# Attention: products with the values held back in the matmul order, a deeper probability ring, and reworked borders between phases

**Profiler page.** How to read it: one execution, slowest core, us unless ns; L and a number is a source line. 1 busy time by engine, 2 the same in 40 slices (tenths; PEclk the granted TensorE clock), 3 DMA queues, 4 the chain that set the end, 5 groups by cost and what they waited for, 6 DMA issues and landing times. The chain is left out here.

```text
span 1648.9 us, 27484 instructions
## 1 busy us (share of the span) xinstructions
PE 1363.3 (83%) x9558; PEld 612.6 (37%) x9558; DVE 1286.8 (78%) x2288; ACT 989.9 (60%) x1292; POOL 317.0 (19%) x574
## 2 busy tenths in 40 slices
PE   4786999999999999999999869985577656796785
PEld 2443222232222223222222126664243333584542
DVE  6996898989899898989989237776789992753564
ACT  3541457878788787878878946552465532363431
POOL 2210100102011010201101123220001663003432
PEclk9896688999999999999999979998688787897897
DMA  6875302422303242330420255664532445665544
GB/s 215 263 248 154 65 8 42 75 42 37 80 5 72 41 76 42 41 76 5 72 41 12 41 168 154 204 199 153 169 118 64 140 168 169 211 202 164 173 150 157
DMA packets 158280, 186.21 MB, mean 113 GB/s; under 512 B 18116, under 2 KB 134212, under 8 KB 157124
## 3 DMA queue, kind: packets, MB, share of 16 engines
q1 hardware_dynamic: 152008, 167.77, 37.4%
q0 software_dynamic: 6144, 16.79, 3.2%
HBM read 100.88 MB, written 83.36 MB: 112 GB/s over the span
## 5 line engine op out<-in xcount | busy, mean ns | idle before, releaser
L1244 DVE TENSOR_REDUCE att_m_part<-att_mx 128x1 f32<-128x512 f32 (+3 forms) x1152 | 681.3, 652 | 63.9 <-PE att_mx L1310 31.9
L1272 ACT ACTIVATE att_prob<-att_score,late_score_scale 128x1024 f32<-128x1024 f32 (+3 forms) x640 | 593.6, 986 | 190.9 <-PE att_score L1349 187.3
L1310 PE MATMUL att_mx<-early_kop,early_qop 48*128 48x512 f16 (+3 forms) x1280 | 356.7, 379 | 36.1 <-DVE att_m_part L1244 19.9
L1332 PE MATMUL att_pv<-att_prob,early_v 128*32 128x512 f32 (+3 forms) x2560 | 315.2, 566 | 2.0 <-POOL att_prob L1211 1.9
L1349 PE MATMUL att_score<-early_qop,early_kop 50*128 50x512 f16 (+3 forms) x1280 | 268.2, 369 | 8.3 <-ACT att_prob L1272 7.3
L1310 PEld LDWEIGHTS att_mx<-early_kop,early_qop 48*128 48x128 f16 x1280 | 97.5, 95 | 379.3 <-DVE att_m_part L1244 334.3
L1211 POOL TENSOR_SCALAR_AFFINE_SELECT att_prob<-att_prob 128x256 f32<-128x256 f32 x256 | 102.8, 407 | 701.6 <-ACT att_prob L1272 700.6
L2088 PE MATMUL rwkv_prod<-rwkv_xm,late_mixT 128*128 128x512 f32 x192 | 100.6, 679 | 29.7 <-ACT rwkv_kvr L2051 13.6
L1349 PEld LDWEIGHTS att_score<-early_qop,early_kop 50*128 50x128 f16 x1280 | 76.3, 96 | 75.5 <-ACT att_prob L1272 60.0
L2310 POOL DMA_INDIRECT moe_yg<-results,routing_slot_i x64 | 62.7, 980 | 167.7 <-DMA results<-moe_y 127.4
L1860 POOL DMA_INDIRECT rows<-rwkv_xs,routing_slot_i x64 | 65.9, 1030 | 135.0 <-DVE routing_slot_i L1951 101.0
(11 more groups left out here) (254 smaller groups left out, 1782.5 us busy)
## 6 DMA issues: line engine op xcount, KB each, us to landing
moe_xt<-rows SPq DMA_DIRECT2D x46, 256.0 KB, 2.9
results<-moe_y SPq DMA_DIRECT2D x46, 256.0 KB
qk<-qkv_parts SPq DMA_DIRECT2D x32, 256.0 KB, 4.0
va<-qkv_v SPq DMA_DIRECT2D x8, 1024.0 KB, 6.5
early_v<-va SPq DMA_DIRECT2D x8, 1024.0 KB, 7.4
routing_xp<-parts SPq DMA_DIRECT2D x32, 256.0 KB
rows<-att_zeros SPq DMA_DIRECT2D x8, 864.0 KB, 6.2
early_kop<-qk SPq DMA_DIRECT2D x48, 128.0 KB, 4.4
```

The costliest lines, as they stand in the source:

```text
L1244: nc.vector.tensor_reduce(cells[:, sides[0]:sides[-1] + 1, some], mx[:, banks[0]:banks[-1] + 1, 0:len(hps) * w].rearrange("p a (h w) -> p ...
L1272: nc.scalar.activation(prob[:, r % (PROBS * HP), :, n0:], score[:, r % 2, :, n0:], ACT.Exp, scale=late_weights.score_scale[:, 0:1])\
L1310: op = nc.tensor.matmul(bank[:, n * w:(n + 1) * w], qop[rows, slot, t, hp, i * P:(i + 1) * P], kop[rows, slot, hp, c * GT:c * GT + w], sta ...
L1332: op = nc.tensor.matmul(pv[at, n0:], v[:, slot, j, at], prob[:, (st * HP + h // 2) % (PROBS * HP), h % 2, n0:], start=(j == 0), stop=(j == ...
```

**Old kernel.**

| what | value |
|---|---|
| time, median of 3 runs (us) | 1644.99 (1643.02 to 1653.98) |
| the profiled execution: its time, span (us) | 1650.89, 1648.9 |
| TensorE matmul busy | 1363.3 us, 83% |
| VectorE busy | 1286.8 us, 78% |
| ScalarE busy | 989.9 us, 60% |
| reductions of the maxima, VectorE, line 1244 | 1152 in 681.3 us, mean 652 ns |
| exponentials, ScalarE, line 1272 | 640 in 593.6 us, mean 986 ns |
| products with the values, TensorE, line 1332 | 2560 in 315.2 us |

**Computes.**

```python
xn = _layernorm(x, axis=-1)
x = x + _L0_attn_ref(xn, ...) + _L0_ffn_ref(xn, ...)
xn = _layernorm(x, axis=-1)
x = x + _L1_attn_ref(xn, ...) + _L1_ffn_ref(xn, ...)
# _L0_attn_ref, its core
att = jnp.einsum('bhtd,bhsd->bhts', q, k) * scale
att = jnp.where(causal_mask[None, None], -jnp.inf, att)
att = jax.nn.softmax(att, axis=-1)
o = jnp.einsum('bhts,bhsd->bhtd', att, v)
```

**Modification.** In the list schedule, a product with the values is passed over while a max or a score could start within 200 ns and fewer than three whole key blocks of scores are waiting for their product; the probability ring grows from four key blocks to eight. At the borders: the later query blocks and the values of the first iteration are loaded at the start of attention instead of at the end of QKV; the identity, the first two normalised inputs of the ffn phase and the reciprocal denominators of the first batch are made ready during attention; the maxima of the expert weights are taken one by one inside the ffn phase, whose VectorE loop is unrolled; and the first inputs of RWKV are loaded at the end of the ffn phase, with the first blend ahead of the expert weights' scales. `rolling` is the loop with its middle in a hardware loop; `unrolled` writes every step out.

```diff
-    def maxima(self, nc, dve):
+    MAXIMA = 4
+
+    def maximum(self, nc, dve, i):
+
         top = self.scales.top
-        dve.wait_ge(self.loaded, self.LOADED)
-        nc.vector.tensor_reduce(top[:, 0:1], self.router_w[:, :, :], AX.XY, ALU.max, apply_absolute_value=True)
-        nc.vector.tensor_reduce(top[:, 1:3], self.shared_w[:, :, :, :], AX.XY, ALU.max, apply_absolute_value=True)
-        for n, cols in enumerate((self.GATES, self.UPS)):
-            nc.vector.tensor_reduce(top[:, cols], self.expert_w[:, n].rearrange("p k e d -> p e k d"), AX.XY,
+        if i == 0:
+            dve.wait_ge(self.loaded, self.LOADED)
+            nc.vector.tensor_reduce(top[:, 0:1], self.router_w[:, :, :], AX.XY, ALU.max, apply_absolute_value=True)
+            nc.vector.tensor_reduce(top[:, 1:3], self.shared_w[:, :, :, :], AX.XY, ALU.max, apply_absolute_value=True)
+        elif i < 3:
+            nc.vector.tensor_reduce(top[:, (self.GATES, self.UPS)[i - 1]],
+                                    self.expert_w[:, i - 1].rearrange("p k e d -> p e k d"), AX.XY,
                                     ALU.max, apply_absolute_value=True)
-        nc.vector.tensor_reduce(top[:, self.DOWN:], self.down_w[:, :, :], AX.XY, ALU.max, apply_absolute_value=True)\
-            .then_inc(self.scales.found, 1)
+        else:
+            nc.vector.tensor_reduce(top[:, self.DOWN:], self.down_w[:, :, :], AX.XY, ALU.max, apply_absolute_value=True)\
+                .then_inc(self.scales.found, 1)
...
+class FeedInputs:
+
+    def __init__(self, s):
+        self.ident = s.sb("ident", [P, P])
+        self.ident_in = s.sem("ident_in")
+        self.xp = s.sb("xp", [P, 2, 2, KC, GT], F16)
+        self.xp_in = [s.sem(f"xp_in{p}") for p in range(2)]
+
+    def load(self, eng, parts_d, g):
+        for part in range(2):
+            eng.dma_start(self.xp[:, g % 2, part], parts_d[part, :, :, bass.ds(g * GT, GT)]).then_inc(self.xp_in[g % 2], 16)
...
             unrolled(step, 4)
-            att_in.load_q(sp, qk_d, 0, 0, 0, slice(1, att_in.QB), att_in.second_in)
             sp.sem_inc(att_in.first_in[0], att_in.FIRST - 16 * 2 * att_in.LOADS)
-            sp.wait_ge(v_stored[0], 16 * (1 + G // 2))
-            att_in.load_v(sp, va_d, 0, 0, 0)
             for b in range(2):
...
-    PROBS = 4
+    PROBS = 8
+    HELD = 3
...
-        hand, back, mask, row, copy = 250, 120, 420, 6500, 580
+
+        hand, back, mask, row, copy, soon = 250, 120, 420, 6500, 580, 200
...
-            when, kind = min((max(pe, when), turn[kind], kind) for when, kind in ready)[::2]
+            ready = [(max(pe, when), turn[kind], kind) for when, kind in ready]
+            others = [at for at in ready if at[2] != "value"]
+            if others and min(others)[0] <= pe + soon and done["score"] // HP < done["value"] + HELD:
+                ready = others
+            when, kind = min(ready)[::2]
             n = done[kind]
...
+            def load_den():
+                for slot in range(2):
+                    sp.wait_ge(o_stored[slot], O_STORE * (1 + NIT // B * QB // 2))
+                sp.dma_start(den[:, :], batch_rows(den_d, 0)).then_inc(den_in, 16)
+                for g in range(2):
+                    feed.load(sp, parts_d, g)
+
+            def store_rden():
+                sp.wait_ge(rden_done, 1)
+                sp.dma_start(batch_rows(rden_d, 0), rden[:, :]).then_inc(rden_out, 16)
...
-                for t in range(LATE - 1):
+                att_in.load_q(sp, qk_d, 0, 0, 0, slice(1, 2), att_in.second_in)
+                att_in.load_v(sp, va_d, 0, 0, 0)
+                send_m(0, 0, 0)
+                att_in.load_q(sp, qk_d, 0, 0, 0, slice(2, QB), att_in.third_in)
+                for t in range(1, LATE - 1):
                     send_m(0, 0, t)
                 load(0, 1, 1)
...
+                if it == NIT - 2:
+                    load_den()
                 store(it, 2)
+                if it == NIT - 1:
+                    store_rden()
...
+            dve.wait_ge(den_in, 16)
+            nc.vector.reciprocal(rden[:, :], den[:, :]).then_inc(rden_done, 1)
             late_weights.means(nc, dve)
...
+    MAXIMA_FROM = G - 1 - expert_weights.MAXIMA
...
-        ident = s.sb("ident", [P, P])
+        ident, xp, xp_in = feed.ident, feed.xp, feed.xp_in
         ones = s.sb("ones", [1, P])
         zero = s.sb("zero", [P, KC])
-        den = s.sb("den", [P, HEADS * N // P])
-        rden = s.sb("rden", [P, HEADS * N // P])
+        den = s.sb("den", [P, HEADS * T // P])
+        rden = s.sb("rden", [P, HEADS * T // P])
...
-            load_xn(0, 0, 0)
-            sp.dma_start(den[:, :], rows).then_inc(den_in, 16)
+            load(0, 0, 0)
+            sp.dma_start(den[:, :], batch_rows(den_d, 1)).then_inc(den_in, 16)
             sp.dma_start(wo[:, :, :], w_out_d.rearrange("(k p) n -> p k n", p=P)).then_inc(w_in, 16)
             sp.dma_start(b2[:, :], b2_d.rearrange("(o c) -> o c", o=1).broadcast_to([P, C])).then_inc(w_in, 16)
-            load_xn(1, 1, 0)
-            sp.wait_ge(rden_done, 1)
-            sp.dma_start(rden_d.rearrange("h (q t) -> (h q) t", q=P // HEADS), rden[:, :]).then_inc(rden_out, 16)
-            sp.wait_ge(rden_out, 16)
-            for slot in range(2):
-                load(slot, slot, 0)
-            sp.wait_ge(set_done, 1)
-            with nc.allow_non_contiguous_dma(reason="a column of zeros"):
-                for b in range(B):
-                    sp.dma_start(xn1T_d[:, :, b, 0], zero[:, :]).then_inc(zero_stored, 16)
+            load(1, 1, 0)
...
             body((0, 0, 0), True, False, False)
+            sp.wait_ge(rden_done, 1)
+            sp.dma_start(batch_rows(rden_d, 1), rden[:, :]).then_inc(rden_out, 16)
             body((1, 1, 0), True, True, False)
+            clear_firsts()
+            expert_weights.load(sp, *expert_ds)
+            sp.wait_ge(rden_out, 16)
             with sp.Fori(0, (G - 4) // 2) as i:
                 for r in range(2):
                     body((i * 2 + (2 + r), r, i), True, True, True)
-            expert_weights.load(sp, *expert_ds)
             for g in range(G - 2, G + 2):
                 body((g, g % 2, 0), False, g - 1 < G, True)
+                if g == G:
+                    sp.wait_ge(zero_stored, 16 * B)
+                    sp.wait_ge(xn_out[0], 48 * (1 + T // GT // 2 + 1))
+                    for b in range(B):
+                        blended.load(sp, xn1T_d, b)
...
                     low(*new, range(2, FC))
-
-            rolling(dve, step, 4)
-            expert_weights.maxima(nc, dve)
+                    if 0 <= new[0] - MAXIMA_FROM < expert_weights.MAXIMA:
+                        expert_weights.maximum(nc, dve, new[0] - MAXIMA_FROM)
+
+            unrolled(step, 4)
...
+class BlendInputs:
+
+    def __init__(self, s):
+        self.x = s.sb("x", [P, B, KC, GT + 1])
+        self.x_in = [s.sem(f"x_in{b}") for b in range(B)]
+
+    def load(self, eng, xnT_d, n):
+        b, use = n % B, n // B
+        eng.dma_start(self.x[:, b], xnT_d[:, :, b, use * GT:use * GT + GT + 1]).then_inc(self.x_in[b], 16)
...
                 for stage, n in zip((blend, state, outcome), at):
-                    if n is not None:
+                    if n is not None and (stage, n) != (blend, 0):
                         stage(n)
...
+            blend(0)
             expert_weights.vector(nc, dve, out_ps)
             expert_weights.router_parts(nc, dve)
```

More of the change, by code:

```diff
@@ L616 @@
     LOADS = 6
-    FIRST, SECOND, REST = 16 * (LOADS + HP * LOADS), 16 * HP * LOADS, 16
+    FIRST, SECOND, THIRD, REST = 16 * (LOADS + HP * LOADS), 16 * LOADS, 16 * HP * LOADS, 16
     def __init__(self, s):
@@ L630, in __init__ @@
         self.second_in = s.sem("second_in")
+        self.third_in = s.sem("third_in")
         self.blocks = [(a, row, part) for a in range(2) for row, part in enumerate(((0, 0), (0, 1), (1, 0)))]
@@ L668, in unrolled, with qkv_phase @@
         step([(m - k, (m - k) % 2, (m - k) // 2) if 0 <= m - k < n else None for k in range(depth)])
-def qkv_phase(nc, x_d, w_qkv_d, cos_d, sin_d, ident_d, late_weights, late_ds, att_in, mask_d, lift_d,
+def qkv_phase(nc, x_d, w_qkv_d, cos_d, sin_d, ident_d, late_weights, late_ds, att_in, feed, mask_d, lift_d,
               parts_d, qk_d, va_d):
@@ L679, in qkv_phase @@
         w = WeightSplit(s, "w_qkv", KC * W3)
-        ident = att_in.ident
+        ident = feed.ident
         ones = s.sb("ones", [1, P])
@@ L687, in qkv_phase @@
         rot = s.sb("rot", [P, QK, KC, GT])
-        parts = s.sb("parts", [P, 2, QK, KC, 2, GT], F16)
+        parts = [feed.xp, s.sb("parts", [P, 2, KC, 2, GT], F16)]
         v = s.sb("v", [P, 2, HEADS // HG, TG, HG, 2 * D])
@@ L729, in load_weights @@
                              w_qkv_d.rearrange("(k p) n -> p k n", p=P)).then_inc(w.loaded, 16)
-                sp.dma_start(ident[:, :], ident_d).then_inc(att_in.ident_in, 16)
+                sp.dma_start(ident[:, :], ident_d).then_inc(feed.ident_in, 16)
```

(70 more changed lines are left out.)

12 lines of the change are left out of this document (2 added, 10 removed).

**After the run.** Faster: a run takes 1.8% less time than it did.

The changed kernel takes 1619.22 us (median of 10 runs, 1610.77 to 1623.06) against 1647.39 us of the kernel before beside it: a ratio of 0.9823, interval 0.9798 to 0.9847, that is 28 us less. The profiled execution has a span of 1619.1 us.

The account below looks back on a forecast made before the run. The prediction took VectorE's reductions of maxima to bound the middle of attention. From 1645 us it took 24 us for held products and 20 us for the borders, giving 1601 us, between 1578 and 1626 us.

Parts of the forecast that it names:

- VectorE's reductions of the maxima bound the middle of attention: Middle of attention: VectorE cannot shrink, reducing maxima for 91.48 us of every 100; its remaining idle time is waiting for TensorE.
- 24 us from this: Attention: letting up to three products wait saves 24 us, somewhat less than half of VectorE's about 58 us of waiting.
- 3 us from the first border: QKV to attention: VectorE idles 14.06 us; taking the query and value loads out of it should give 3 us.
- 9 us from the second border: Attention to ffn: the 6.40 us identity wait and 5.50 us before the first output-weight product mostly go, 9 us.
- 11 us from the third border: Ffn to RWKV: of VectorE's 14.6 us through expert maxima, scales and a wait for the blend, about 11 us go.
- 3 us given back in the ffn phase: Ffn phase: the expert maxima moved inside it cost about 3 us, as VectorE often goes straight into the output sums.
- the 20 us of the borders: The three phase borders together, less what the maxima give back inside the ffn phase: 20 us saved.
- The path to a slower kernel: Attention: held products come due in clusters, VectorE and ScalarE starve, 40 us more, 1665 us; slower by over 1%: 0.03.

**Why the prediction was right in its total and wrong in its parts.**

The main cause of the 28 us is that products with the values are held back. With the attention part of the change alone, borders as before, the kernel took 1611.93 us, 0.9811 of the kernel before; with everything else of the change and nothing held, 0.9977. The deeper probability ring is not part of it: with the ring back at four and three blocks held it took 1613.99 us, 0.9821. The forecast of 1601 us, in a range of 1578 to 1626 us, contains the measured 1619.22 us, but it said 44 us less where 28 came, and the two terms of its sum missed in opposite directions: attention gave 8.5 us more than its term, and the borders over 20 us less than theirs. That the total lies in the range is in part luck.

**VectorE's reductions of the maxima bound the middle of attention, and delayed products give it fewer waits: right.** Its waits for TensorE between 200 and 850 us went from 48.9 to 18.9 us, and it reduces for 96.1 us of 100 instead of 91.5.

**24 us from this: too small, 32.5 us came.** From its start to the end of its maxima attention took 767.4 us before and 734.9 us after. The forecast took somewhat less than half of VectorE's waiting and counted all of it as a question of order: it put TensorE's lateness down to products and to narrow and masked chunks, and did not look at TensorE's clock. In the kernel before, once per iteration, TensorE has 3.5 us with nothing but maxima; right after it the granted clock is 0.50 (1.2 GHz) for about 7 us, and VectorE is busy only 4.36 us of 6 there. In three of the five iterations from 347 to 825 us the clock falls once more, for some 3.4 us, with all kinds of matmuls ahead of the fall. With holding, the clock is 1.00 (2.4 GHz) in every window from 300 to 800 us. The Trainium skill, "TensorE: Matmul & The Clock Gate", section "What's actually happening", says that the array's clock is passed at half or in full by how busy TensorE has recently been; the two levels in the rows here, 0.50 and 1.00, agree. That too little work lets the clock fall is not shown by them, since TensorE counts as busy for 4.11 us of the 5 us ahead of the fall. In a run without holding, in which three products per iteration were moved into that stretch, iterations of the same matmul order took 95.90 us at a mean clock of 0.95 and 92.57 us at 1.00; with holding they take 91.02 us. That makes the clock about two thirds of the gain and the better order one third, by a single iteration at full clock. VectorE's idle time within the half-speed stretches of the kernel before, 1.79 and 2.69 us in two iterations that became 3.8 and 5.1 us shorter, makes it about half; both are estimates. Filling that one stretch alone was not enough (0.9988 of the kernel before; the clock still fell, there and elsewhere), and neither was holding back only the products of the last four key blocks of an iteration (0.9970): what helps is a backlog of products through the whole iteration. When the stretch was forced back while holding, the clock fell again and the maxima of attention took 751.7 us, between 734.9 and 767.4; scores came later too in that run, so that its 1646.22 us do not price the clock alone. How the clock's part divides over the places of an iteration stays open.

**3 us from the first border, QKV to attention: right.** With the query and value loads moved out of it, attention begins 3.5 us earlier (2.7 to 5.5 us in all the runs with the new borders).

**9 us from the second border, attention to ffn: 2 us came.** The step that failed is that two waits were taken off as if nothing stood behind them. The forecast added up two idle times of TensorE, 6.40 us for the identity and 5.50 us before the first attention product with the output weights, and took both off. From the first matmul of the phase to that product it takes 24.2 us before (956.76 to 980.96) and 24.3 us after (920.37 to 944.63). The identity is there early, but the phase still waits 5.39 us for GpSimd's first fills; and the load of the denominators, issued at 922.42 us, now stands in the queue behind the big loads of the first group, issued from 920.03 us on. It takes 8.4 us to land, against 4.3 us in the kernel before, where it stood ahead of them. The DMA issues of the kernel after from 915 to 935 us (KB each, us to landing):

```profile
ffn_o<-heads_out SPq DMA_DIRECT2D x2, 512.0 KB
ffn_den<-den SPq DMA_DIRECT2D x1, 128.0 KB, 8.4
```

VectorE, in order, waits 7.06 us for them with its reciprocal (1.23 us in the kernel before), while ten low parts of the first group wait behind it (a low part is what is left of a value after its half-precision high part); they then come in one run of 14.09 us, and TensorE waits for these. The Trainium skill, "DMA: Bandwidth & Descriptors", section "Queues, rings and completion order", says that on each DMA engine descriptors are consumed in ring order; the 8.4 us for 128 KB fit. A wait that was removed was replaced by one behind it; this was read from the trace and not tried.

**11 us from the third border, ffn to RWKV, and 3 us given back in the ffn phase: wrong in both halves; 0.9 us came and 11.5 us were paid.** The step that failed is that VectorE's 14.6 us between the last low part and the first blend (the mixing of neighbouring tokens that opens RWKV) were taken for the path. In the kernel before, ScalarE's part of that blend was waiting for its input from DMA meanwhile, and in the changed kernel ScalarE still waits for the phase to begin (line 1440 belongs to the ffn phase); the waits of 1090 to 1190 us, before and after:

```profile
ACT rwkv_xm L2034 <- DMA rwkv_x<-xn1T: 14.4, 1, 14.4
```

```profile
ACT rwkv_xm L2092 <- PEq L1440: 9.7, 1, 9.7
```

The maxima of the expert weights lay in a gap that stays. With the four maxima put back behind the loop, the idle time of VectorE ahead of the blend shrinks from 9.74 to 1.67 us and the first scan comes no later. Inside the ffn phase the forecast saw that VectorE goes straight from the last low part to the output sums and yet took only 3 us; there 8.3 us of its work lengthened the path. From first to last output sum the phase takes 158.5 us with the maxima inside and 143.75 us with them behind, and the whole kernel with them behind takes 1594.56 us, 0.9733 of the kernel before. Part of the saved load time is lost again as well, by order: on TensorE the two matmuls for the expert scales stand ahead of the products of the first blend, and with that blend now ahead of the scales on VectorE, TensorE waits: its first product for the blend starts 5.1 us after the blend, against 1.5 us in the kernel before. This was read from the traces and not tried (waits of the kernel after, 1105 to 1180 us):

```profile
PE rwkv_out_ps L155 <- DVE experts_weights_apart L135: 5.1, 1, 5.1
```

So the 20 us of the borders became 6.4 us saved and 11.5 us paid. With the expert maxima left where they were, the forecast of 1601 us would have been close to the 1594.56 us measured, by a sum whose terms were still wrong; of the 27 us between the two profiled executions, 13.1 us lie behind the first scan of RWKV and are not explained.

**The path to a slower kernel** that was named, held products coming due in clusters, did not occur: TensorE's longest wait for masked probabilities in attention is 0.4 us, against 0.3 us before, and VectorE's and ScalarE's waits for TensorE fell (from 135.5 to 120.3 us for ScalarE between 200 and 850 us).

**What to carry to other kernels.**

Where one engine works at another's pace, look at the granted clock of TensorE around each stretch in which it has little to do: here the loss came after the stretch, when work returned at half speed, and a small backlog of work that nobody was waiting for was worth keeping. Before moving work off an engine at a phase border, look at what the next phase's first instruction waits for: if that is a transfer or another engine, the work may be free where it stands, and inside a loop in which that engine feeds the next step it can cost its full length or more (here 14.7 us for 8.3 us of work). After a wait is removed, read what stands next behind it in the same queue.

**What was not expected of the hardware.**

- The clock fell behind a stretch in which TensorE only refilled the maxima at VectorE's pace. In the stretch itself VectorE lost nothing (4.97 us busy of 5); the loss came in the 6 us after it, when all kinds of matmuls were back and ran at half speed. At 486 us it fell without such a stretch; what lets it fall was not settled.
- In the ffn phase 8.3 us of added VectorE work made the phase 14.7 us longer, with the mean granted clock at 0.94 instead of 0.98. How much of the other 6.4 us is the clock was not separated.
- From the first RWKV scan to the end, a part that the attention variants share with the changed kernel, the seven profiled executions with the new borders (the changed kernel and six variants of it) lie between 449 and 462 us, and the two with the old ones at 459 and 465 us. What makes these differences stays open; they are why the stages, and not the totals, carry the reading above.
